# Toeplitz tiles of a long convolution: loaded behind the quad stores, in four row blocks without their constant zeros

## The diff under test

SyncE stores quad 0 before the taps. Of the Toeplitz loads only group 0 stays on ScalarE's queue, one step later (behind the evacuation of quad 4); groups 1 to 3 go to SyncE's queue behind the last quad store. Each load is four DMAs of 32 rows. The block that starts at row p is read 256 - p taps wide, so 832/1024 of the bytes of before are moved. The columns that no DMA writes now are set to zero by VectorE once in each of the six slots: three memsets of 512, 1024 and 512 float32 elements a partition; slots 0 and 1 behind quad 3, slots 2 and 3 behind quad 5, slots 4 and 5 behind quad 11. TensorE waits for all six before the convolution.

```diff
@@ -228,7 +228,7 @@
                  "quad_done quad_act quad_dve x2_done x4_done "
                  "act_modes powers_ready e_tr table_done taps_mm taps_evac taps_split taps_zero taps_stored "
                  "ln4_stats ln4_rstd ln4_nmr squares_ready n4_ready u_hi_done u_ready beta_added conv_half summed gelu_done "
-                 "skip_loaded taps_stored_pool ln6_rstd tr5 evac5 w_done glu_tanh ln5_stats ln5_rstd brow_set y5_made y5_scaled x3_done "
+                 "skip_loaded toep_cleared taps_stored_pool ln6_rstd tr5 evac5 w_done glu_tanh ln5_stats ln5_rstd brow_set y5_made y5_scaled x3_done "
                  "skip_cleared stored dve_step act_step pool_step dve_modes").split()
         s = {n: sem(n) for n in names}
         toep_loaded = [sem(f"toep_loaded{i}") for i in range(TSLOTS)]
@@ -263,8 +263,10 @@
 
             if g >= TSLOTS:
                 queue.wait_ge(s["conv_half"], 2 * (g - TSLOTS + 1))
-            rows = bass.AP(tap_dram, g * GROUP * 2 * (P + S), [[2, P], [2 * (P + S), GROUP], [1, 2 * S]])
-            queue.dma_start(toep[g % TSLOTS].rearrange("p h l c -> p h (l c)"), rows).then_inc(toep_loaded[g % TSLOTS], 16)
+            for p in range(0, P, 32):
+                rows = bass.AP(tap_dram, g * GROUP * 2 * (P + S) + 2 * p, [[2, 32], [2 * (P + S), GROUP], [1, 2 * (S - p)]])
+                queue.dma_start(toep[g % TSLOTS][p:p + 32, :, 0:S - p, :].rearrange("p h l c -> p h (l c)"),
+                                rows).then_inc(toep_loaded[g % TSLOTS], 16)
 
         def store_taps(queue, ch, stored):
 
@@ -310,15 +312,16 @@
             sp.wait_ge(s["taps_zero"], 1)
             sp.dma_start(tap_dram[:, S:P + S, :].rearrange("h l c -> h (l c)"),
                          zeros).then_inc(s["taps_stored"], 16)
+            store_quad(0)
             sp.wait_ge(s["taps_split"], 1)
             for ch in range(4):
                 store_taps(sp, ch, "taps_stored")
-            for n in range(2 * QUADS):
+            for n in range(1, 2 * QUADS):
                 store_quad(n)
             sp.wait_ge(s["taps_stored"], 16 * 5)
             sp.wait_ge(s["taps_stored_pool"], 16 * 4)
 
-            for g in range(2, GROUPS):
+            for g in range(1, GROUPS):
                 if g == TSLOTS - SHARED:
 
                     sp.wait_ge(y_back[0][TEAMS - 1], 16 * HALVES)
@@ -475,10 +478,10 @@
                     make_rstd(3, i - 2, "lnf_stats", "lnf_rstd", i - 2)
                 if W_STEP <= i:
                     quad_evac(2 * (i - W_STEP))
-                if i >= CHUNKS + 2:
+                if i == CHUNKS + 3:
                     act.wait_ge(s["taps_stored"], 16 * 5)
                     act.wait_ge(s["taps_stored_pool"], 16 * 4)
-                    load_toeplitz(act, i - CHUNKS - 2)
+                    load_toeplitz(act, 0)
             for n in range(QUADS, 2 * QUADS, 2):
                 quad_evac(n)
             for i in range(CHUNKS + 1):
@@ -868,6 +871,13 @@
                 high, low = (taps_hl[:, :, :, c] for c in range(2))
                 link(nc.vector.tensor_copy(high, taps[:, :, :]))
                 tt(low, taps[:, :, :], high, ALU.subtract).then_inc(s["taps_split"], 1)
+
+            def clear(k):
+
+                tile = toep[k][:, :, :, :].rearrange("p h l c -> p h (l c)").bitcast(F32)
+                nc.vector.memset(tile[32:64, :, S - 32:S], 0.0)
+                nc.vector.memset(tile[64:P, :, S - 64:S], 0.0)
+                nc.vector.memset(tile[96:P, :, S - 96:S - 64], 0.0).then_inc(s["toep_cleared"], 1)
 
             make_nmr(1, 1)
             for i in range(CHUNKS + 4):
@@ -911,10 +921,20 @@
                 if i == 0:
                     rest_of_modes()
                     route()
+                elif i == CHUNKS + 2:
+                    clear(0)
+                    clear(1)
+                elif i == CHUNKS + 3:
+                    clear(2)
+                    dve.wait_ge(s["taps_stored"], 16 * 5)
+                    dve.wait_ge(s["taps_stored_pool"], 16 * 4)
+                    clear(3)
                 elif i == 1:
                     centre_experts()
             for n in range(QUADS + 1, 2 * QUADS, 2):
                 quad_evac(n)
+            for k in range(TSLOTS - SHARED, TSLOTS):
+                clear(k)
 
 
             for i in range(CHUNKS + 2):
@@ -1129,8 +1149,9 @@
             pe.wait_ge(s["quad_act"], QUADS)
             pe.wait_ge(s["quad_dve"], QUADS)
             pe.wait_ge(s["taps_evac"], 4)
+            pe.wait_ge(s["toep_cleared"], TSLOTS)
             for g in range(GROUPS):
-                pe.wait_ge(toep_loaded[g % TSLOTS], 16 * (g // TSLOTS + 1))
+                pe.wait_ge(toep_loaded[g % TSLOTS], 4 * 16 * (g // TSLOTS + 1))
                 for part in range(2):
                     n = 2 * g + part
                     if n >= 8:
```

## The computation

```python
# x: (16, 256, 128)
x = x + attn_a(layernorm(x))     # token shift, key/value, exp, scan, output
x = x + ffn(layernorm(x))        # each of 256 positions uses one of 8 experts
x = x + attn_b(layernorm(x))
x = x + ffn(layernorm(x))

def attn_b(x, A_re, A_im, log_dt, C_re, C_im, D, W_out, b_out, gamma, beta):
    K = 2.0 * jnp.einsum('hn,hnl->hl', Ct, P).real      # 256 taps for each of 128 channels
    Kf = jnp.fft.rfft(K, n=2 * L, axis=-1)
    uf = jnp.fft.rfft(x, n=2 * L, axis=1)
    y = jnp.fft.irfft(uf * Kf.T[None], n=2 * L, axis=1)[:, :L]   # causal convolution
    y = gelu(y + x * D) @ W_out + b_out
    y = y[..., :H] * sigmoid(y[..., H:])
    return layernorm(y) * gamma + beta
```

## Baseline

| | |
|---|---|
| time, median of 3 | 292.49 us (292.3 to 295.51) |
| profiled execution | 291.51 us, span 289.4 us |
| busy share of the span | PE 55%, DVE 70%, ACT 45%, POOL 37% |
| mean granted TensorE clock | 0.858 |
| DMA | 34.84 MB, mean 120 GB/s |
| Toeplitz loads, median to landing | ACT queue 14.9 us, SP queue 11.9 and 14.3 us |

### One profiled run, no edit

How to read it: one execution, slowest core, us unless ns; L and a number is a source line. 1 busy time by engine, 2 the same in 40 slices (tenths; PEclk the granted TensorE clock), 3 DMA queues, 4 the chain that set the end, 5 groups by cost and what they waited for, 6 DMA issues and landing times.

```text
span 289.4 us, 3814 instructions
## 1 busy us (share of the span) xinstructions
PE 160.1 (55%) x1112; PEld 119.3 (41%) x1112; DVE 204.0 (70%) x685; ACT 129.4 (45%) x317; POOL 107.8 (37%) x125
## 2 busy tenths in 40 slices
PE   0110045828497599969430000899899389998000
PEld 0110032414254356647430000899788256777000
DVE  1889979999857758983016794997187868856145
ACT  2660044582889888542101989124344413233000
POOL 9459701934523551231021000860068700544310
PEclk9999999999869779999855555599999959999755
DMA  6940000011110000009999999393000000036786
GB/s 169 263 95 1 0 0 1 8 56 48 56 55 0 0 1 1 0 7 220 339 382 379 398 375 349 115 379 115 2 0 0 1 0 2 28 117 186 232 250 184
DMA packets 46627, 34.84 MB, mean 120 GB/s; under 512 B 4280, under 2 KB 45440, under 8 KB 46608
## 3 DMA queue, kind: packets, MB, share of 16 engines
q1 hardware_dynamic: 40032, 25.97, 29.5%
q0 software_dynamic: 1728, 4.33, 4.9%
q10 hardware_dynamic: 4848, 4.33, 4.6%
HBM read 24.79 MB, written 8.32 MB: 114 GB/s over the span
## 4 chain that ended last, share of the span: by engine, by line
PE 31%; DVE 23%; ACT 18%; DMA 16%; issue 7%; POOL 2%; SPq 1%; ACTq 1%; DVEq 0%; POOLq 0%
PE bank L1030 9%; DMA y_dram<-y_quad 7%; PE bank L1168 5%; ACT xn L361 4%; DMA toep<-y_dram,slot_i 4%; ACT shared L361 3%; PE bank L1046 3%; PE bank L1143 3%; DVE stat L661 3%; PE bank L1144 3%; DMA z<-y_dram,slot_i 2%; ACT shared L386 2%; DMA shared<-in_L_attn_a_output_w 2%; PE bank L1008 2%; PE bank L1146 1%
## 5 line engine op out<-in xcount | busy, mean ns | idle before, releaser
L600 POOL TENSOR_TENSOR X<-X,bias_nat 128x512 f32<-128x512 f32 x16 | 21.6, 1358 | 44.6 <-DVE X L967 18.9
L1143 PE MATMUL bank<-x_sorted,toep 128*128 128x64 f16 x96 | 17.3, 222 | 34.1 <-DVE x_sorted L931 34.1
L661 DVE BATCH_NORM_STATS2 stat<-X 128x6 f32<-128x128 f32 x128 | 27.6, 277 | 4.9 <-DMA X<-in_L_attn_a_x 4.4
L1046 PE MATMUL bank<-w_sorted,x_sorted 128*128 128x128 f32 x184 | 24.8, 290 | 8.5 <-ACT y_quad L401 4.5
L355 ACT ACTIVATE rstd<-mv,col 128x4 f32<-128x4 f32 x32 | 9.3, 292 | 43.9 <-DVE mv L664 43.8
L1046 PEld LDWEIGHTS bank<-w_sorted,x_sorted 128*128 128x128 f32 x184 | 23.5, 202 | 11.0 <-issue 7.0
L1030 PE MATMUL bank<-perm,X 128*128 128x368 f32 x64 | 23.1, 522 | 5.3 <-issue 5.3
L1030 PE MATMUL bank<-perm,shared 128*128 128x368 f32 x64 | 24.9, 540 | 0.0
L1143 PEld LDWEIGHTS bank<-x_sorted,toep 128*128 128x128 f16 x96 | 9.9, 103 | 34.4 <-DVE x_sorted L931 34.4
L571 POOL TENSOR_TENSOR mixd<-shared 128x256 f32<-128x256 f32 x8 | 5.8, 726 | 44.3 <-ACT shared L361 44.2
L818 DVE COPY y_quad<-bank 128x512 f32<-128x512 f32 (+1 forms) x12 | 7.8, 646 | 20.2 <-DMA y_dram<-y_quad 9.6
(11 more groups left out here) (209 smaller groups left out, 499.5 us busy)
## 6 DMA issues: line engine op xcount, KB each, us to landing
toep<-tap_dram SPq DMA_DIRECT2D x4, 2048.0 KB, 11.9
y_dram<-y_quad SPq DMA_DIRECT2D x20, 256.0 KB, 2.7
toep<-tap_dram ACTq DMA_DIRECT2D x2, 2048.0 KB, 14.9
shared<-tap_dram SPq DMA_DIRECT2D x2, 2048.0 KB, 14.3
X<-in_L_attn_a_x SPq DMA_DIRECT2D x8, 256.0 KB, 5.5
out_y<-X SPq DMA_DIRECT2D x8, 256.0 KB, 3.5
w_sorted<-wT SPq DMA_DIRECT2D x23, 64.0 KB, 1.8
y_dram<-y_quad SPq DMA_DIRECT2D x4, 192.0 KB, 5.7
```

The lines of the kernel that those rows point to most:

```text
L600: tt(xv, xv, bias_nat[:, :, :].unsqueeze(1).to_broadcast([P, PAIR, HALVES, D]), ALU.add).then_inc(s["biased"], 1)
L661: i = nc.vector.bn_stats(stat[which - 1][:, c, q, :], src[:, q, :])
L1046: i = mm(bank[(7, 3)[n % 2]][:, k * D:(k + 1) * D], x_sorted[:, n // QUADS % TEAMS, j, :, :].rearrange("p s b -> p (s b)"), w_sorted[:, j, :],
L1143: mm(o, near[:, :, 0], u, start=True, stop=False)
```

## A guess before measuring

It took a relay of transfers and two elementwise engines, not TensorE, as the bound. add_ffn 2.8 us earlier, perhaps 0.3 lost at the second gather, convolution unchanged: 292.5 - 3 = 289.5 us, range 286 to 292.6.

## Timing with the edit

Slower: a run takes 5.2% more time than it did.

The changed kernel took 309.18 us (median of 6 runs, 306.55 to 310.36) against 294.47 us for the kernel before in the same series (292.3 to 295.51). The ratio is 1.0525 with a 95% interval of 1.0472 to 1.0577: slower by 5%. The profiled execution took 308.99 us, with a span of 307.0 us against 289.4.

The account below looks back on a forecast made before the run.

Parts of the forecast that it names:

- 1.7 MB take 4.7 us, at 360 GB/s: Load ahead of the quad stores: of 4 MB, 1.7 MB stays, about 4.7 us at 360 GB/s instead of 11.6.
- the convolution keeps its length: Convolution on TensorE: it was to take as long as before, starting near 179 us.
- The loads have time, as groups 1 to 5 take 24 us: Toeplitz loads before the convolution: groups 1 to 5, 8.5 MB, about 24 us from 148 on; convolution start near 179.
- The rival that came true: Toeplitz loads: 32-row blocks move slower, 10 us each; groups 6 and 7 land late, about 297 us; over 2% slower, chance 0.06.
- The first gather lands near 147: Ahead of add_ffn: gather lands near 147, clears 4 and 5 end at 151.7; add_ffn starts then, not 154.46, 2.8 us earlier.
- the relief from taking one load out of the way of the quad stores: Quad stores: the loads ahead of them shrink from 4 MB to 1.7 MB, about 4.7 us instead of 11.6.
- A clear costs 2.4 us of VectorE (2.25 predicted): Clears on VectorE: each 512 + 1024 + 512 elements at about 1.07 ns an element, about 2.25 us; six are added.
- The convolution starts 27.2 us after VectorE's first addition of FFN rows: From add_ffn to the convolution: ScalarE is nearly always busy, so the convolution starts 27 us after add_ffn, whenever that is.
- The evacuations of quads wait less for stores: Last quads: ScalarE lost 5.30 us and VectorE 3.62 on stores behind two 2 MB loads; the change shortens that queue.

## Afterwards

### Why the prediction was wrong

**Main cause.** The change cut each Toeplitz load into four DMAs, each to 32 neighbouring SBUF partitions, and such a DMA runs at little more than half the rate: 206 GB/s in the changed kernel during the convolution, against 377 in the kernel before (190 to 195 us). A load of 1.7 MB takes 1.70 / 0.206 = 8.3 us, longer than the 2.1 MB load of before at 360 GB/s (5.8 us). Seven such loads queue one behind another from 150.7 us on, together with the gathers, and TensorE wants one about every 2.9 us. The last load lands at 217.5 us, 3 us before the convolution ends. The convolution grew from 22.8 to 34.4 us, TensorE being busy for 23.8 of them.

With full-width rows and the partitions of each DMA changed, from 32 neighbours to every fourth, the time fell from 324.32 to 292.26 us. With the changed kernel's own row lengths and every fourth partition it was 292.14 instead of 309.18 us (a kernel that leaves out taps that are not zero, and measures the rate alone). These kernels also change which DRAM rows one DMA reads. That the limit sits on the side of the partitions fits the blocks of 64, which were no faster than those of 32, and the single DMA of 128 neighbouring rows, which moved 377 GB/s; it was not shown apart.

The Trainium skill describes this on the page "SBUF — State Buffer", in "Door 1: The DMA port swizzle (why `[64,N]` ≈ `[32,N]`)": partitions 0 to 31, and 0 to 63 as well, reach 8 of the 16 ports that DMAs use, with a limit of about 218 GB/s. The runs agree: 208 GB/s with blocks of 32, 202 with blocks of 64, 391 with every fourth partition. The same page says, under "Can I just issue two DMAs to hit both halves?", that DMAs in flight together on the two halves hardly make up for it: two at once were only 6% faster than one. The runs agree with that too: blocks of both halves stood in one queue, issued about 2 us apart and landing 11 to 14 us later, and the rate still stayed near 206 GB/s.

**1.7 MB take 4.7 us, at 360 GB/s.** This is the step that failed, and with it the step that the convolution keeps its length. The prediction took the rate of 128-partition loads for blocks of 32 partitions and counted the saved bytes as saved time. It came to 4.7 us a load and was 8.3. Even on every fourth partition the shorter rows moved at 337 and 317 GB/s between 170 and 180 us, where full rows moved at 386 and 372, which makes 5.2 us a load.

**The loads have time, as groups 1 to 5 take 24 us.** This followed from the same rate. The five carry 8.5 MB, which is 41 us at 206 GB/s, or to about 192 us even without the gathers, six microseconds into the convolution, with groups 6 and 7 still to come.

**The rival that came true was priced too low.** The prediction named slower 32-row blocks as the way to a loss, at 10 us a load and 297 us, and gave a loss of over 2% a chance of 0.06. At just that cost (2.1 MB at 208 GB/s is 10 us) the kernel with full-width blocks took 324.32 us. The price counted only the last two loads, as if the earlier ones stood ready. In fact all loads behind the quad stores form one queue, so each of seven adds its own loss, and the wait starts as soon as the queue's landing times fall behind TensorE's pace.

**The first gather lands near 147, so the clears decide when VectorE starts to add the gathered FFN rows, 2.8 us sooner.** The gather landed at 158 us. In the kernel whose four DMAs a load each write every fourth partition, with all clears in place, it still landed at 154.2 us, and VectorE waited 0.98 us for it after its last clear, so the clears did not set the start there. What was mis-sized is the relief from taking one load out of the way of the quad stores: 6.9 us in the prediction (11.6 less 4.7). The gather waits for the store of quad 5. These rows of the kernel before evacuate quad 5, and quad 9 into the same buffer:

```profile
135.76 0.56 DVE L818 COPY y_quad<-bank 128x384 f32<-128x384 f32 x1 [0.73 <-PE bank L1046]
...
145.12 0.69 DVE L818 COPY y_quad<-bank 128x512 f32<-128x512 f32 x1 [5.94 <-DMA y_dram<-y_quad]
```

From the end of its evacuation until its buffer was used again, which waits for the store, it took 8.8 us (136.32 to 145.12). The two loads that were issued ahead of it landed at 144.3 and 155.2 us: it never waited for all of the second. With the new order of loads and stores alone the same stretch took 8.2 us, and in the changed kernel, with the shorter load, 7.0 us (140.84 to 147.88). The gather's second DMA, the one that landed last, took 7.2 us before and 8.0 in the changed kernel, where it shares the DMA engines with the slow loads. With the new order alone VectorE's addition began 1.3 us sooner, counted from the cast of the taps, and no gain shows in the times (293.51 against 294.0 us). The kernel with every fourth partition, which has the new order, the clears and the saved bytes, was faster than the kernel before by 0.8% (ratio 0.9924, 0.9856 to 0.9993), about 2 us instead of 3; as it leaves out taps, this is an estimate of what the change could be worth at the right rate.

**What held.** A clear costs 2.4 us of VectorE (2.25 predicted), though partly by luck: the memsets are busy for 1.88 us, less than predicted (0.89 to 0.95 ns an element instead of 1.07), and the gaps between them, which the sum left out, add 0.55. The convolution starts 27.2 us after VectorE's first addition of FFN rows before the change (154.46 to 181.70) and 27.9 us after it (158.07 to 185.96). The evacuations of quads wait less for stores: VectorE 1.4 us instead of 9.6 and ScalarE 2.7 instead of 8.5. But with the new order alone it was still 5.9 and 7.6 us; in the changed kernel much of the time that was a wait is now taken by the clears.

**Not part of the cause, and left open.** After the convolution the changed kernel is another 1.7 us slower. The granted clock is 0.50 of full speed (1.2 instead of 2.4 GHz) in the 5 us behind the convolution, where before it was 1.00, and it fell after TensorE had stood idle between groups. How much of the 1.7 us this makes up was not measured apart. Another 1.9 us were lost between the cast of the taps and the convolution: 1.3 ahead of the first addition, where the gather lands later, and 0.6 behind it. With every fourth partition this stretch took 52.0 us, against 54.2 before and 56.2 in the changed kernel.

### What to carry to other kernels

Before a load is cut along the partitions, ask which partitions each piece reaches, not how many: 32 neighbours ran at 208 GB/s and 64 neighbours at 202, but 32 taken as every fourth at 391. If rows are to be trimmed, the saving in bytes (19% here) must beat the loss in rate (45% here). Sets that are spread over all partitions kept most of the rate, but they are no way out for this matrix: each of them holds one of the rows 0 to 3, which need all or nearly all of their 256 taps, so nothing much can be trimmed without leaving out taps. And when loads form one queue, price a slower rate for every load in the queue against the pace of its consumer, not for the last ones alone.

### What the runs showed of the hardware that was not expected

The busy share of the DMA engines does not tell that they run at little more than half their rate. Between 170 and 175 us it read 1.09 at 360 GB/s before the change and 1.15 at 214 GB/s after it. A packet of about 800 bytes held its engine for 71 ns in the changed kernel, and for 37 ns with every fourth partition; the GB/s beside the share show the loss.

Zero memsets on VectorE took 485 ns for 512 float32 elements a partition, on 32 and on 128 partitions alike, and 912 ns for 1024, on 64 and on 128. Clearing fewer partitions saved nothing: clears of the same slots over all 128 partitions, 512 + 1024 elements, came round every 1.6 us against 2.4 for the three smaller ones.
